# One set of 128 columns for the recurrent gate products of two lanes, gates of both lanes in shared PSUM banks, a new opening and order

## What was changed

The two PSUM tensors of the gates, one for each lane, become one of four banks; a bank holds four chunks of the gates, each with the 64 columns of lane 0 beside the 64 of lane 1. `hidden(..., both)` loads each weight once and multiplies the slots of both lanes in one matmul of 128 columns. So `hidden_rz(0)` moves from ahead of the scores of lane 0 to behind the query of lane 1, and the round begins with the scores of lane 0 in one piece. In the opening, too, the set is made for both lanes; the columns of lane 1 are written again in round 1 before they are read. The sum of squares of the slots is first added over the four chunks on VectorE (`chunk_sums`), and one float32 matmul with ones stands where there were four. `inputs(1)` also waits until the gates of lane 0 were read. On VectorE, `total_out(1)` moves ahead of `new_slots(0)`, and `place(r, "w3")`, rows of the next context, moves behind `update_out(1)`. In the opening, squares, scaled rows, the query of lane 1, the softmax of lane 0 and the turned blocks change places, and the last third of the context of batch 1 is loaded by GpSimd's queue.

```diff
+        chunk_sum = [scratch[:, n, 768:832] for n in range(2)]
...
-        gate = [ctx.enter_context(nc.psum_tensor(f"gate{n}", [P, 2, 512], F32)) for n in range(2)]
+        gates = ctx.enter_context(nc.psum_tensor("gates", [P, 4, 512], F32))
+        gate = gates[:].rearrange("p b (c n k) -> p (b c) n k", n=2, k=K)
 
         def fold_bank(f):
             return score[1][:, 512 * (f % 2):512 * (f % 2) + 512]
 
         def turn_bank(t):
-            return gate[1 - t % 4 // 2][:, t % 2, :]
+            return gates[:, 2 * (1 - t % 4 // 2) + t % 2, :]
...
-            load_context(1, (2,), late_in)
...
+            pool.wait_ge(folded, NF)
+            pool.dma_start(unit[1][:, 18:HALVES].rearrange("p s d -> p (s d)").bitcast(F32),
+                           dram.ctx[1][8 * P:12 * P, :].rearrange("(p t) d -> p (t d)", t=4)).then_inc(late_in, 16)
+            slot_root(1, 1)
...
-                act.activation(rz[n], gate[n][:, 0, :], ACT.Tanh, scale=0.5 / WS).then_inc(rz_tanh[n], 1)
+                act.activation(rz[n].rearrange("p (g k) -> p g k", k=K), gate[:, 0:8, n], ACT.Tanh, scale=0.5 / WS).then_inc(rz_tanh[n], 1)
...
+                    squared(1, i - GC // 2, i - GC // 2 + 1)
+                if i == 9:
                     exponentials(0, 1)
             act.wait_ge(h0_stored, 16)
             load_next(2)
+            squared(1, 6, 8)
             attn_high(0, 1)
-            squared(1, 0, MT)
-            high_tiles(1, 0, 5)
+            squared(1, 8, MT)
+            high_tiles(1, 0, 10)
             gates_out(0, 1)
-            high_tiles(1, 5, MT)
             slots_on(0, 1)
+            high_tiles(1, 10, MT)
...
+            def chunk_sums(n, event):
+                if event > ITERS * PAIRS:
+                    return
+                dve.wait_ge(h_sq[n], event)
+                dve.tensor_reduce(chunk_sum[n], h_squared[n].rearrange("p c k -> p k c"), AX, ALU.add).then_inc(chunks_summed[n], 1)
...
+                st.after(st(dve.scalar_tensor_tensor(f, r, 1.0, gate[:, 8:12, n], ALU.add, ALU.mult)))
+                dve.scalar_tensor_tensor(f, f, 0.5, gate[:, 12:16, n], ALU.mult, ALU.add).then_inc(cand_sum[n], 1)
...
                 place(r, "w2")
                 if both:
                     candidate(0, r + 1)
+                inverted = total_out(1, r)
+                if both:
                     new_slots(0, r + 1)
                     slots_low(0, r + 2)
-                place(r, "w3")
-                inverted = total_out(1, r)
+                    chunk_sums(0, r + 2)
                 update_out(1, r, inverted)
                 if r + 2 < ROUNDS:
                     seed(0, r + 2)
                 row_norms(r, "w7")
+                place(r, "w3")
                 place(r, "w7")
                 if r + 2 < ROUNDS:
                     q_out(0, r + 2)
                 candidate(1, r)
                 new_slots(1, r)
                 slots_low(1, r + 1)
+                chunk_sums(1, r + 1)
...
             seed(0, 1)
-            q_out(0, 1)
             for i in range(GC):
                 b_row(DC + i)
                 low_tiles(0, min(2 * i, MT), min(2 * i + 2, MT))
+                if i == 3:
+                    q_out(0, 1)
                 if i >= GC // 2:
                     whh_low(2 * i - GC, 2 * i - GC + 2)
-                if i == 10:
+                if i == 9:
...
+            seed(1, 1)
+            update_out(0, 1, total_out(0, 1))
             norms(1)
-            low_tiles(1, 0, 3)
-            update_out(0, 1, total_out(0, 1))
-            low_tiles(1, 3, 5)
+            low_tiles(1, 0, 10)
             candidate(0, 1)
             new_slots(0, 1)
-            low_tiles(1, 5, MT)
             slots_low(0, 2)
-            seed(1, 1)
+            chunk_sums(0, 2)
+            low_tiles(1, 10, MT)
...
             def slot_squares(n, step):
 
-                pe.wait_ge(h_sq[n], step)
-                for dc in range(DC):
-                    mm = pe.matmul(score[n][:, 448:512], c.ones32[:], h_squared[n][:, dc], start=(dc == 0), stop=True,
-                                   skip_group_check=True)
-                mm.then_inc(sq_summed[n], 1)
+                pe.wait_ge(chunks_summed[n], step)
+                pe.matmul(score[n][:, 448:512], c.ones32[:], chunk_sum[n], start=True, stop=True, skip_group_check=True)\
+                    .then_inc(sq_summed[n], 1)
...
+            def lanes(both):
+
+                return slice(0, 2) if both else 1
+
+            def biases(bank, both):
+
+                width = 2 * K if both else K
+                out = gates[:, bank, :] if both else gate[:, DC * bank:DC * bank + DC, 1]
+                pe.matmul(out, c.bias16[:], c.pick[:, bank // 2, DC * (bank % 2):DC * (bank % 2) + DC].unsqueeze(2).to_broadcast([P, DC, width]),
+                          start=True, stop=True, skip_group_check=True)
+
+            def hidden(a, b, both):
+                n = lanes(both)
+                chunks([gate[:, g, n] for g in range(a, b)],
+                       lambda i, dc, o: whhT[:, (whh_lo_at if i else whh_hi_at)(a + o), dc], lambda i, dc: hs_both[:, n, i, dc], False)
+
+            def hidden_rz(both):
+                biases(0, both)
+                biases(1, both)
+                hidden(0, 8, both)
+
+            def hidden_n(both):
+                biases(2, both)
+                biases(3, both)
+                hidden(8, GC, both)
...
             def inputs(n, step):
                 pe.wait_ge(u_split[n], step)
-                cols = [gate_cols(n, g) for g in range(8)] + [gate_cols(n, 12 + g) for g in range(4)]
-                chunks(cols, lambda i, dc, o: Bt[:, i, dc, o * P:(o + 1) * P], qs[n], False).then_inc(gated[n], 1)
+                if n == 1 and step + 1 < ROUNDS:
+                    pe.wait_ge(rz_tanh[0], step + 1)
+                    pe.wait_ge(cand_sum[0], step + 1)
+                cols = [gate[:, g, n] for g in range(8)] + [gate[:, 12 + g, n] for g in range(4)]
+                chunks(cols, lambda i, dc, o: Bt[:, i, dc, o * P:(o + 1) * P], lambda i, dc: qs[n][:, i, dc], False).then_inc(gated[n], 1)
 
             def one_round(r):
                 both = r + 1 < ROUNDS
                 if both:
-                    hidden_rz(0)
-                    scores(0, r + 1, 0, 4)
+                    scores(0, r + 1)
                 if r > 1:
                     slot_squares(1, r)
-                if both:
-                    scores(0, r + 1, 4, MT)
-                if r > 1:
                     query(1, r)
-                hidden_rz(1)
+                hidden_rz(both)
                 scores(1, r)
                 if both:
                     update(0, r + 1)
-                    hidden_n(0)
-                hidden_n(1)
+                hidden_n(both)
                 if both:
                     inputs(0, r + 1)
...
+            pe.wait_ge(folded_lo, NF)
+            slot_squares(1, 1)
+            query(1, 1)
             update(0, 1)
-            pe.wait_ge(folded_lo, NF)
             pe.wait_ge(bias_out, 2)
             pe.wait_ge(picks, 6)
             pe.wait_ge(whh_turned[0], 16)
-            biases(0, 0)
-            hidden(0, 0, 7)
+            biases(0, True)
+            biases(1, True)
+            hidden(0, 7, True)
             pe.wait_ge(whh_turned[1], 16)
-            hidden(0, 7, 8)
-            hidden_n(0)
+            hidden(7, 8, True)
+            hidden_n(True)
             inputs(0, 1)
-            slot_squares(1, 1)
-            query(1, 1)
             slot_squares(0, 2)
             query(0, 2)
```

More of the change, by code:

```diff
@@ L271, in recurrence @@
         sq_summed, q_done, q_split = sems("sq_summed"), sems("q_done"), sems("q_split")
+        chunks_summed = sems("chunks_summed")
         seeded, rooted, rows_seeded = sems("seeded"), sems("rooted"), sem("rows_seeded")
@@ L304, in tiles_in @@
             spans = ({"w2": (0, 2), "w3": (2, 4), "w7": (4, 8)}, {"w1": (8, 10), "w1b": (10, MT)},
-                     {"w1": (0, 1), "w1b": (1, 4), "w4": (4, 6), "w2": (6, 10), "w3": (10, MT)})[m]
+                     {"w1": (0, 2), "w1b": (2, 5), "w4": (5, 7), "w2": (7, 11), "w3": (11, MT)})[m]
             b = 2 * k + (1, 1, 2)[m]
@@ L318, in _, with load_context @@
         def _(sp):
-            def load_context(b, groups=(0, 1, 2), landed=None):
+            def load_context(b, groups=(0, 1, 2)):
                 n_rows = dram.ctx[b]
@@ L323, in load_context @@
                     sp.dma_start(dst, n_rows[4 * P * j:4 * P * (j + 1), :].rearrange("(p t) d -> p (t d)", t=4))\
-                        .then_inc(landed or ctx_in[b % 3], 16)
+                        .then_inc(ctx_in[b % 3], 16)
             def load_tail(b):
@@ L444, in _ @@
             slot_root(0, 1)
+            pool.wait_ge(folded, NF)
+            pool.dma_start(unit[1][:, 18:HALVES].rearrange("p s d -> p (s d)").bitcast(F32),
+                           dram.ctx[1][8 * P:12 * P, :].rearrange("(p t) d -> p (t d)", t=4)).then_inc(late_in, 16)
```

(26 more changed lines are left out.)

## The computation

```python
Pn = rmsnorm(P, input_norm_w)
k_proj = Pn @ Wk.T
v_proj = Pn @ Wv.T
for _ in range(3):
    sn = rmsnorm(slots, slot_norm_w)
    q_proj = sn @ Wq.T
    scores = jnp.einsum('bkd,bmd->bkm', q_proj, k_proj) * SCALE
    attn = jax.nn.softmax(scores, axis=-2)
    attn = attn / (jnp.sum(attn, axis=-1, keepdims=True) + EPS)
    updates = jnp.einsum('bkm,bmd->bkd', attn, v_proj)
    # gru_cell(updates, slots, ...)
    gx = updates @ wih.T + bih
    gh = slots @ whh.T + bhh
    r = sigmoid(xr + hr); z = sigmoid(xz + hz); n = tanh(xn + r * hn)
    slots = (1.0 - z) * n + z * slots
```

## Baseline

| what | value |
|---|---|
| median of 3 runs | 1038.71 us (1036.05 to 1039.94) |
| profiled execution | 1035.87 us, span 1034.1 us |
| granted TensorE clock, mean | 0.922 |
| PE busy | 865.8 us (84%) |
| PE weight loads busy | 698.9 us (68%) |
| DVE busy | 590.7 us (57%) |
| ACT busy | 359.8 us (35%) |
| POOL busy | 116.1 us (11%) |
| 110 to 150 us (end of the opening) | PE busy 24.37 of 40 us, clock 0.76 |
| 150 to 200 us (first rounds) | PE busy 47.96 of 50 us, clock 0.96 |
| 400 to 450 us (in the rounds) | PE busy 43.87 of 50 us, clock 0.97 |
| 600 to 650 us (in the rounds) | PE busy 43.61 of 50 us, clock 0.97 |

### Profiler output for the unedited kernel

The page is one execution under the profiler, slowest core; times in us unless marked ns, Lnnn a source line. Parts: engine busy times, 40 slices in busy tenths (PEclk is TensorE's granted clock), DMA queues, the critical chain, the costliest instruction groups (busy, mean ns, idle before and its releaser), DMA issues. The chain is left out here.

```text
span 1034.1 us, 38119 instructions
## 1 busy us (share of the span) xinstructions
PE 865.8 (84%) x17686; PEld 698.9 (68%) x17686; DVE 590.7 (57%) x1000; ACT 359.8 (35%) x651; POOL 116.1 (11%) x354
## 2 busy tenths in 40 slices
PE   4578469988989989889989797876878758999997
PEld 1434468988989989889889797775447534444443
DVE  2656346685765856675857656335327754445543
ACT  2555423342524324434325312001347332332330
POOL 3020020302221211213021311010000000000000
PEclk9889769999999999999999999977898977999999
DMA  9728970056181362380560806031140002233201
GB/s 346 280 65 144 261 128 14 5 94 181 32 186 63 49 144 87 58 217 4 95 181 20 166 34 124 4 124 42 32 94 19 22 14 99 84 101 122 81 0 41
DMA packets 157734, 99.71 MB, mean 96 GB/s; under 512 B 128844, under 2 KB 141188, under 8 KB 154380
## 3 DMA queue, kind: packets, MB, share of 16 engines
q1 hardware_dynamic: 150720, 94.68, 35.5%
q10 hardware_dynamic: 6540, 2.63, 1.0%
q0 software_dynamic: 320, 0.03, 0.0%
HBM read 59.84 MB, written 2.88 MB: 61 GB/s over the span
## 5 line engine op out<-in xcount | busy, mean ns | idle before, releaser
L915 PE MATMUL gate<-hs,whhT 128*128 128x64 f16 x3456 | 113.9, 195 | 19.5 <-issue 19.5
L985 PEld LDWEIGHTS score<-qa,unit 128*128 128x128 f16 (+1 forms) x2496 | 121.2, 101 | 13.0 <-issue 13.0
L915 PEld LDWEIGHTS gate<-hs,whhT 128*128 128x128 f16 x3456 | 111.2, 99 | 26.8 <-issue 21.4
L985 PE MATMUL score<-qa,unit 128*128 128x64 f16 (+1 forms) x2496 | 122.7, 197 | 7.2 <-issue 5.8
L966 PE MATMUL score<-qa,ctxT 128*128 128x64 f16 x3744 | 119.8, 195 | 10.0 <-issue 5.9
L985 PE MATMUL score<-scratch,unit 128*128 128x64 f16 (+1 forms) x1248 | 121.0, 197 | 7.1 <-issue 7.1
L966 PEld LDWEIGHTS score<-qa,ctxT 128*128 128x128 f16 x3744 | 116.4, 99 | 11.5 <-issue 6.6
L915 PE MATMUL gate<-qa,Bt 128*128 128x64 f16 x3456 | 107.3, 194 | 15.2 <-DVE qa L746 15.2
L985 PEld LDWEIGHTS score<-scratch,unit 128*128 128x128 f16 (+1 forms) x1248 | 114.8, 101 | 2.5 <-issue 2.5
L915 PEld LDWEIGHTS gate<-qa,Bt 128*128 128x128 f16 x3456 | 104.8, 99 | 16.2 <-DVE qa L746 16.2
L1717 PE MATMUL e_hid<-e_xs,e_ws 128*128 128x512 f16 x480 | 109.9, 391 | 0.0
(11 more groups left out here) (230 smaller groups left out, 1315.4 us busy)
## 6 DMA issues: line engine op xcount, KB each, us to landing
unit<-in_ctx_dram SPq DMA_DIRECT2D x24, 1024.0 KB, 9.8
ctxT<-in_L_ffn_routed_w_dram SPq DMA_DIRECT2D x24, 512.0 KB, 3.9
ctxT<-in_L_xattn_gru_wih_dram SPq DMA_DIRECT2D x3, 1024.0 KB, 17.4
ctxT<-in_L_xattn_gru_whh_dram SPq DMA_DIRECT2D x1, 3072.0 KB, 25.7
ctxT<-in_L_attn_Wqkv_dram SPq DMA_DIRECT2D x12, 256.0 KB, 8.0
ctxT<-in_L_ffn_shared_w_dram SPq DMA_DIRECT2D x6, 512.0 KB, 7.5
tail<-in_ctx_dram SPq DMA_DIRECT2D x8, 130.0 KB
unit<-in_L_xattn_Wq_dram SPq DMA_DIRECT2D x1, 1024.0 KB, 5.7
```

Source lines behind the costliest of these rows:

```text
L915: mm = pe.matmul(dst[o], a, b, start=start, stop=True, skip_group_check=True)
L985: mm = pe.matmul(score[n][:, dc * K:(dc + 1) * K], a, q, start=first, stop=True, skip_group_check=True)
```

## Expected

TensorE was taken to set the pace in the rounds, with short idle stretches. The terms 19 + 10 - 3 - 12 + 7 = 21 us saved gave 1018 us, with 1002 to 1034 us for 8 in 10.

## Timing with the edit

The kernel now needs 3.6% less time.

The changed kernel takes 1000.37 us (median of 4 runs, 1000.15 to 1001.72) against 1038.68 us: 38 us less, a ratio of 0.9637 (95% interval 0.9617 to 0.9657). The forecast was 1018 us, at most 1034 and at least 1002, so the gain was larger than any that the range held.

What follows compares the result with a forecast made beforehand.

Steps and rivals of the forecast that it cites:

- The opening: Before the rounds: slots_on(0, 1) ahead of three tiles and lane 1's query filling a wait would save 7 us.
- columns that nobody reads: In the opening, multiplying lane 1's unread columns would give back about 3 us.
- The squares: In the rounds, one matmul instead of four saves 0.88 us in each of 22 sets: 19 us.
- The pairing: Recurrent products: 128 columns cost about 57 ns in place of 60 to 66, saving 10 us over 11 rounds.
- The new waits: In 10 rounds, scores wait 2.6 us for the split query and the chunk sum adds 0.6 us: minus 32 us.
- Given back: TensorE's unexplained idles before recurrent products and its waits for the split update shrink, giving back 20 us.
- 12 for the order: In the rounds, 32 us of added waits less 20 us given back: net minus 12 us.
- The sum: Whole kernel: 19 + 10 - 3 - 12 + 7 = 21 us saved, so 1018 us.

## Looking back

### Why the prediction was right in its direction and wrong in its size

The main cause of the gain is the opening. With the opening of the changed kernel alone, and everything else as before, the kernel took 1008.30 us against 1036.39 us, 28 us less by the medians and 25 us by the ratio of 0.9759; with the opening alone undone, the changed kernel went from a ratio of 0.9637 to 0.9860, 23 us. The whole change is 38 us. The name of the change points at the paired products, but these, with the order they need, add nothing: the kernel with everything changed except them and their order took 998.13 us, ratio 0.9633. Here are the stretches of all kernels, in us from the start of the profiled execution; from "new opening alone" to "the changed kernel" each row adds one part to the row above.

| kernel | first tanh | lane 1's tanh of round 1 | last tanh | end |
|---|---|---|---|---|
| before | 138.0 | 193.9 | 707.3 | 1034.1 |
| earlier half of the new opening alone | 125.8 | 181.7 | 694.2 | 1020.7 |
| later half of the new opening alone | 131.1 | 180.5 | 693.8 | 1020.7 |
| new opening alone | 119.1 | 168.5 | 678.9 | 1004.0 |
| and VectorE's new order | 119.1 | 168.5 | 683.0 | 1008.5 |
| and the sums over chunks | 118.1 | 167.1 | 665.5 | 991.9 |
| and TensorE's new order and larger set, unpaired | 126.5 | 178.8 | 685.1 | 1011.9 |
| and the pairing: the changed kernel | 122.0 | 174.5 | 665.0 | 998.4 |
| changed, with four matmuls of squares | 123.1 | 176.0 | 669.7 | 996.2 |
| changed, with the old opening | 137.7 | 196.8 | 686.9 | 1018.7 |

**The opening: the step that failed.** I expected 7 us less from lane 0's slots being written sooner and lane 1's query filling a wait, and 3 us more for columns that nobody reads: 4 us in all, where 23 to 28 us were measured. I had looked at one wait, the 6.9 us before the squares, and not at the rest of the chain on TensorE: 7.4 us before the second blocks of turned weights, 6.9 us after the first folds, 9.9 us before the update's total, 5.7 us for the split update. Three of them ended in an instruction of VectorE that stood behind others in its queue; the 9.9 us were the softmax of lane 0, for which TensorE had no other work. Two halves of the opening, each run alone, took 16 us (moving the layer norm and the split query out of the way of the folds; folds end at 88.3 us and not at 99.8) and 17 us (rows and squares of batch 1 moved behind or into idle stretches; the split update of lane 0 ends at 117.2 us and not at 131.1). The price of a larger set with unread columns was about right: the first tanh came at 122.0 us with it and at 118.1 us without it, in the kernel that makes the products lane by lane in TensorE's old order.

Of what the opening alone gave, 19 us were there at the first tanh (138.0 against 119.1 us), and 6.5 us more came between it and the second lane's tanh of round 1 (55.9 us before, 49.4 with the opening alone). Reading the opening only up to its end would have missed the latter. It comes with the later half, which alone also has 49.4 us there. Lane 1's squares and query, some 2.5 us of TensorE's work, are done ahead of the first tanh instead of behind it; the wait before lane 0's squares is 4.2 us instead of 6.9; and the rest is the same work at a granted clock of 0.97 instead of 0.91. The 16 and 17 us of the halves are more than the 25 to 28 us of both only within their intervals, 5 us wide to either side: at lane 1's tanh of round 1 the table has 12.2 and 13.4 us for the halves and 25.4 us for both.

**The squares: right in size, but worth less in the new order.** I took 19 us for three of four float32 matmuls. Their busy time fell by 17.5 us (28.2 to 10.7). Added to the kernel with opening and VectorE's order changed, the chunk sums gave 16 us (ratio 0.9790 to 0.9633). In the changed kernel, putting the four matmuls back cost only 3.6 us in the rounds of the profiled execution: TensorE was busy 18.9 us more and idle 15.3 us less. Once the round waits for the split query, the work ahead of that wait is partly free. The time of that kernel was even 6 us shorter (994.31 us, ratio 0.9587 against 0.9637). But in the two profiled executions its last tanh is 4.7 us later, and the blocks behind, which are alike, make up for more than that. So it is not shown that the sum over chunks costs time in the rounds.

**The pairing: mechanism half right.** I expected 10 us from columns alone, 0.5 to 1.3 us a round. Two matmuls of 64 columns took 58.4 ns from start to start and one of 128 took 55.7 ns, which is 0.4 us a round, below my bounds. Yet undoing it in the changed kernel cost 15 us (1014.89 us, ratio 0.9782). In the rounds, 7.9 us of that is busy time, and 7.7 us idle: TensorE's unexplained idles were 28.9 us with 1584 more weight loads and matmuls, and 14.8 us without them. I had credited those idles to the new wait, which would swallow them. It did so only in part: the kernel without pairing has the same wait for the split query (18.9 us) and still has 28.9 of the 38 us.

The traces show what these idles are: waits for instructions. The pages of the profile list the packets that bring them, their MB and their share of time:

```profile
q8 instruction: 135, 2.21, 0.9%
q8 instruction: 122, 2.00, 0.8%
```

The first line is the kernel before, the second the changed one; each packet has 16,384 bytes, and 120 and 106 of them start in the rounds. One starts at 430.68 us in the kernel before; TensorE stands idle from 431.04 us and goes on at 432.88. All 180 unexplained idles in the rounds of the ten traces end 2.2 to 3.0 us behind the start of such a packet, while of TensorE's 220 waits there that a semaphore ended 32 do. By the Trainium skill, page "Runtime: NRT & Kernel Launch", section "Instruction fetch mechanics", an engine's instructions are fetched in blocks of 256 while it runs, mostly hidden. The traces agree: in the kernel before there is one packet for every 253 weight loads and matmuls (30,359 for 120), and 98 of the 120 have no such idle behind them. Without pairing there are 118 packets in the rounds and 20 idles, with it 106 and 10. Fewer packets are thus a part of it; why so many fewer of them stand in the open is not shown.

**The new waits: right in their sum.** I put 32 us on them: 2.6 us for the split query and 0.6 us for the chunk sum in each of ten rounds. The trace has 18.3 us for the query and 14.5 us for the sums in the rounds, 33 us. That the sum fits is luck, as the first was put too high by 8 us and the second too low by 8. One addition over chunks on VectorE took 0.59 us.

**Given back: right in size, but a term was left out.** I counted 20 us for unexplained idles and for the wait for the split update. In the rounds the idles fell from 38.0 to 14.8 us and that wait from 9.5 to 2.8 us, 30 us, less 8 us more of waits for the turned context (2.2 to 10.4 us). Left out was that the kernel before had waits of the new kinds in its rounds already: 12.0 us before the squares, which I had counted to the opening, and 1.7 us for the split query. So the idle time of the rounds did not grow by 12 us but fell by 2. VectorE's new order does shorten the wait for the split update (9.3 to 2.8 us in the rounds, when added to the new opening), but the time did not follow: 1011.72 against 1008.30 us, with intervals that overlap. Added alone in the kernel without pairing, TensorE's new order and the larger set in the opening cost 15 us by the ratios; of the 20 us between the profiled executions, 8.5 lie ahead of the first tanh (144 more pairs, 4.2 us, and an unexplained idle of 2.4 us are among them) and 11.2 in the rounds, where I had put 12 for the order.

**The sum.** In the profiled executions the first tanh came 16 us sooner, where I had 4, and the rounds took 26 us less, where I had 17: TensorE's busy time fell by 24 us and not by 29, its idle time by 2 us instead of growing by 12. By the times of the kernels, what stands beside the opening's 25 to 28 us is 10 to 13 us. That the rounds look near by this measure is luck: errors of both signs cancelled. The untouched blocks behind took 6.6 us longer in the profiled execution of the changed kernel than in that of before, at a lower granted clock (0.70 against 0.83 in like windows of 40 us); without that the miss would have been larger.

Open is how much of the later half's gain is the earlier split update, what sets the clock of the blocks behind, and why four matmuls of squares make the whole time shorter.

### What to carry to other kernels

Before a change is named after its largest part, list every wait on the pacing engine in the opening and ask for each which instruction of the releasing engine's queue stood ahead of it: here five waits of 6 to 10 us, each on VectorE or ScalarE, stood in the opening or just behind it, four of them for an instruction that stood behind others, and shortening them was worth 25 us or more, where all work taken from TensorE in twelve rounds came to half of that. A part's worth depends on what it is added to: one matmul for four in each sum of squares gave 16 us in TensorE's old order, and 3.6 us in the rounds of the new one, as once a round waits for a chain on other engines, work taken from ahead of that wait buys mostly more waiting. A set that needs both lanes' operands costs the filler that one lane's set gave to the other; here that order, with the larger set in the opening, cost 15 us and ate the 15 us that pairing gave.

### What the runs showed of the hardware

- Pairs of weight load (128 columns) and float16 matmul went at 29.2 ns from start to start for 64 columns and at 55.7 ns for 128: on this engine a set of two lanes' columns saves 2.7 ns of 58.4, and one need not fear that 64 columns are held up by the load.
- The unexplained idles of TensorE in the rounds were 33 to 44 us in five kernels with all products lane by lane in the old order of TensorE (38.0 us in that of before), 28.9 us lane by lane in the new order, and 11 to 15 us in three kernels with pairs. All 180 of them in ten traces end 2.2 to 3.0 us behind the start of an instruction packet of 16,384 bytes; of 220 waits for semaphores 32 do.
- The same blocks behind the rounds took 333 us at a mean granted clock of 0.867 and 325 us at 0.900, the two ends of the ten profiled executions.
